# Selective scan: both channel halves of a state in one scan and one product, B spread three states ahead into four buffers, one buffer of gated y

## The diff under test

One scan instruction and one product with C take both halves of a state (1,024 elements). The first decay of each half is set to zero once, ahead of the stage, so that the scan starts anew at the second half. The decay has two buffers in PSUM, delta*u*B has four, and B is spread three states ahead. To make room in PSUM, spread C has one buffer instead of two, and the projection shares its bank with spread B: ScalarE copies the projection to SBUF (`keep_out`), and the next spread of B waits for that copy. Delta times u goes from VectorE to GpSimd, the copy of delta and the gated y have one buffer each.

```diff
-        dbu = sb("dbu", [P, 2, NC, L])
+        dbu = sb("dbu", [P, 4, NC, L])
-        p_da = own.enter_context(nc.psum_tensor("y_p_da", [P, NC, L], F32))
-        p_c = own.enter_context(nc.psum_tensor("y_p_c", [P, 2, L], F32))
-        p_o = own.enter_context(nc.psum_tensor("y_p_o", [P, T, D], F32))
+        p_da = own.enter_context(nc.psum_tensor("y_p_da", [P, 2, NC, L], F32))
+        p_bo = own.enter_context(nc.psum_tensor("y_p_bo", [P, L], F32))
+        p_c = own.enter_context(nc.psum_tensor("y_p_c", [P, L], F32))
+        p_o = p_bo[:].rearrange("p (t d) -> p t d", t=T)
+        OUT_AT = 5
+        AHEAD = 3
+        LAG = 2
...
 # GpSimd
             def batch(b, u, first, after=True):
                 for n in range(NS):
                     pool.wait_ge(b_kept, b * NS + n + 1)
+                    if not (first and n < 4):
+                        pool.wait_ge(h_done, b * NS + n - 3)
+                    nc.gpsimd.tensor_tensor(dbu[:, n % 4], du[:, u], both(bs[:, n % 2]), ALU.mult).then_inc(dbu_done, 1)
+                    if n >= LAG and on_pool(n - LAG):
+                        times_c(b, n - LAG, first)
+                    if n == 10 and after:
+                        step_times_u(b + 1, 1 - u, first)
...
 # TensorE
             def spread_b(b, n, first):
+                if n == OUT_AT + AHEAD + 1 and not first:
+                    pe.wait_ge(o_kept, b)
+                nc.tensor.matmul(p_bo[:], pick[:, n], R["bc"][:, bass.ds(b * L, L)], ...).then_inc(b_done, 1)
             def spread_c(b, n, first):
-                if not (first and n < 2):
+                if not (first and n < 1):
...
+                        pe.wait_ge(*hc_ready(b, n - 1))
             def batch(b, u, first, before=True, after=True):
                 for n in range(NS):
+                    if n + AHEAD < NS or after:
+                        spread_b(b, n + AHEAD, first and n + AHEAD < NS)
                     if n >= 3:
                         gather(b, n - 3, first)
                     elif before:
                         gather(b - 1, NS - 3 + n, False)
                     spread_c(b, n, first)
+                    if n == OUT_AT and before:
+                        project(b - 1, 1 - u, b * NS + OUT_AT + AHEAD + 1)
...
 # ScalarE
+            def keep_out(b, first):
+                act.wait_ge(o_done, b + 1)
+                if not first:
+                    act.wait_ge(o_added, b)
+                nc.scalar.activation(os[:], p_o, ACT.Copy).then_inc(o_kept, 1)
+            def batch(b, u, first, before=True, after=True):
                 for n in range(NS):
                     if n + 1 < NS:
+                        decays(b, u, n + 1, first)
...
+                    if n + AHEAD < NS:
+                        keep_b(b, n + AHEAD, first)
+                    elif after:
+                        keep_b(b + 1, n + AHEAD - NS, False)
                     if n >= 1 and on_pool(n - 1):
                         keep_c(b, n - 1, first)
+                    if n == OUT_AT and before:
+                        keep_out(b - 1, isinstance(b, int) and b == 1)
...
 # VectorE
+            def scan(b, n, first):
+                dve.wait_ge(dbu_done, b * NS + n + 1)
+                if not (first and n < 4):
+                    dve.wait_ge(*hc_ready(b, n - 4))
+                dve.wait_ge(da_done, b * NS + n + 1)
+                nc.vector.tensor_tensor_scan(h[:, n % 4].rearrange("p c t -> p (c t)"),
+                                             p_da[:, n % 2].rearrange("p c t -> p (c t)"),
+                                             dbu[:, n % 4].rearrange("p c t -> p (c t)"), 0.0,
+                                             ALU.mult, ALU.add).then_inc(h_done, 1)
...
+                nc.vector.tensor_tensor(hc[:, n % 4], h[:, n % 4], both(p_c[:]), ALU.mult).then_inc(hc_done, 1)
             def add_out(b):
-                nc.vector.tensor_tensor(rows, rows, p_o[:], ALU.add).then_inc(o_added, 1)
+                nc.vector.tensor_tensor(rows, rows, os[:], ALU.add).then_inc(o_added, 1)
...
-                    if n == 10 and after:
-                        step_times_u(b + 1, 1 - u, first)
```

More of the change, by code:

```diff
@@ L1795, in state_space @@
         opw, dpar = R["opw"], R["dpar"]
-        dl = sb("dl", [P, 2, NC, L])
+        dl = sb("dl", [P, NC, L])
         du = sb("du", [P, 2, NC, L])
         bs = sb("bs", [P, 2, L])
-        dbu = sb("dbu", [P, 2, NC, L])
+        dbu = sb("dbu", [P, 4, NC, L])
         h = sb("h", [P, 4, NC, L])
@@ L1802, in state_space @@
         cs = sb("cs", [P, L])
-        yz = sb("yz", [P, 2, NC, L])
-        p_b = own.enter_context(nc.psum_tensor("y_p_b", [P, L], F32))
-        p_da = own.enter_context(nc.psum_tensor("y_p_da", [P, NC, L], F32))
-        p_c = own.enter_context(nc.psum_tensor("y_p_c", [P, 2, L], F32))
+        yz = sb("yz", [P, NC, L])
+        os = sb("os", [P, T, D])
+        p_da = own.enter_context(nc.psum_tensor("y_p_da", [P, 2, NC, L], F32))
+        p_bo = own.enter_context(nc.psum_tensor("y_p_bo", [P, L], F32))
+        p_c = own.enter_context(nc.psum_tensor("y_p_c", [P, L], F32))
         p_y = own.enter_context(nc.psum_tensor("y_p_y", [P, NC, L], F32))
-        p_o = own.enter_context(nc.psum_tensor("y_p_o", [P, T, D], F32))
-        (du_done, b_done, c_done, b_kept, da_done, dbu_done, h_done, hc_done, y_sum, yu, yz_done, o_done, o_added) = (
+        p_o = p_bo[:].rearrange("p (t d) -> p t d", t=T)
+        (du_done, b_done, c_done, b_kept, da_done, dbu_done, h_done, hc_done, y_sum, yu, yz_done, o_done, o_kept, o_added) = (
             sem(n) for n in ("du_done", "b_done", "c_done", "b_kept", "da_done", "dbu_done", "h_done",
-                             "hc_done", "y_sum", "yu", "yz_done", "o_done", "o_added"))
-        dl_done, c_kept, hc_pool = sem("dl_done"), sem("c_kept"), sem("hc_pool")
+                             "hc_done", "y_sum", "yu", "yz_done", "o_done", "o_kept", "o_added"))
+        dl_done, c_kept, hc_pool, da_zero = sem("dl_done"), sem("c_kept"), sem("hc_pool"), sem("da_zero")
         block = own.enter_context(nc.Block())
-        TILES = NS * NC
         SHARE = 4
+        OUT_AT = 5
+        AHEAD = 3
+        LAG = 2
         def on_pool(n):
@@ L1822, in state_space, with both, hc_ready @@
         K_POOL = sum(on_pool(n) for n in range(NS))
-        HC_DVE = (NS - K_POOL) * NC
-        def hc_ready(b, n, c):
+        def both(x):
+            return x.unsqueeze(1).to_broadcast([P, NC, L])
+        def hc_ready(b, n):
             if n < 0:
@@ L1829, in hc_ready, with step_times_u, batch @@
             if on_pool(n):
-                return hc_pool, (b * K_POOL + n // SHARE) * NC + c + 1
-            return hc_done, b * HC_DVE + sum(not on_pool(m) for m in range(n)) * NC + c + 1
+                return hc_pool, b * K_POOL + n // SHARE + 1
+            return hc_done, b * (NS - K_POOL) + sum(not on_pool(m) for m in range(n)) + 1
         @block.gpsimd
         def _(pool):
+            def step_times_u(b, u, first):
+                tok = bass.ds(b * L, L)
+                if not first:
+                    pool.wait_ge(dbu_done, (b - 1) * NS)
+                nc.gpsimd.tensor_tensor(du[:, u], R["delta"][:, :, tok], R["u"][:, :, tok], ALU.mult).then_inc(du_done, 1)
             def times_c(b, n, first):
                 pool.wait_ge(c_kept, b * K_POOL + n // SHARE + 1)
[L1838 to L1845, removed]
+                pool.wait_ge(h_done, b * NS + n + 1)
+                if not (first and n < 4):
+                    pool.wait_ge(y_sum, b * NS + n - 3)
+                nc.gpsimd.tensor_tensor(hc[:, n % 4], h[:, n % 4], both(cs[:]), ALU.mult).then_inc(hc_pool, 1)
+            def batch(b, u, first, after=True):
                 pool.wait_ge(du_done, b + 1)
@@ L1848, in batch @@
                     pool.wait_ge(b_kept, b * NS + n + 1)
-                    for c in range(NC):
-                        if not (first and n < 2):
[L1851 to L1854, removed]
+                    if not (first and n < 4):
[5 more added lines that the diff above has]
+                        step_times_u(b + 1, 1 - u, first)
+            step_times_u(0, 0, True)
             batch(0, 0, True)
             batch(1, 1, False)
-            with pool.Fori(1, B // 2) as i:
+            with pool.Fori(1, B // 2 - 1) as i:
                 for u in range(2):
                     batch(i * 2 + u, u, False)
+            batch(B - 2, 0, False)
+            batch(B - 1, 1, False, after=False)
         @block.tensor
@@ L1864, in spread_b @@
             def spread_b(b, n, first):
+                if n >= NS:
+                    b, n = b + 1, n - NS
                 if not (first and n == 0):
                     pe.wait_ge(b_kept, b * NS + n)
-                nc.tensor.matmul(p_b[:], pick[:, n], R["bc"][:, bass.ds(b * L, L)], start=True, stop=True).then_inc(b_done, 1)
+                if n == OUT_AT + AHEAD + 1 and not first:
+                    pe.wait_ge(o_kept, b)
```

(126 more changed lines are left out.)

## The computation

```python
deltaA = exp(einsum('bld,dn->bldn', delta, A))
deltaBu = einsum('bld,bln,bld->bldn', delta, B, u)
def step(h, inp):                       # along l
    dA, dBu, Ct = inp
    h = dA * h + dBu
    return h, einsum('bdn,bn->bd', h, Ct)
y = scan(step, h0, ...) + u * D
y = y * silu(res)
out = y @ out_proj_w + residual
```

## Where the time went without the edit

| what | value |
|---|---|
| median of 3 runs | 1626.33 us |
| profiled execution: its own time, its span | 1627.99 us, 1625.6 us |
| stage of the scan, first to last VectorE instruction | 1139.18 to 1616.28 us |
| busy from 1139 to 1618 us (479 us) | VectorE 451.7, GpSimd 408.4, TensorE 348.9, ScalarE 266.0 us |
| granted TensorE clock there | 0.92 of full speed |
| delta times u on VectorE (line 1977) | 8 instructions, 12.4 us |
| gate product on VectorE (line 2009), both factors in SBUF | 16 instructions, mean 1292 ns |
| last add on VectorE (line 2014), one operand in PSUM | 8 instructions, mean 682 ns |
| GpSimd product of 128x1024 in the stage ahead (line 1674) | 2.34 us |

### One profiled run, no edit

How to read it: one execution, slowest core, us unless ns; L and a number is a source line. 1 busy time by engine, 2 the same in 40 slices (tenths; PEclk the granted TensorE clock), 3 DMA queues, 4 the chain that set the end, 5 groups by cost and what they waited for, 6 DMA issues and landing times. The chain is left out here.

```text
span 1625.6 us, 22417 instructions
## 1 busy us (share of the span) xinstructions
PE 1215.0 (75%) x5892; PEld 602.0 (37%) x5892; DVE 1206.9 (74%) x2132; ACT 844.5 (52%) x1287; POOL 770.7 (47%) x674
## 2 busy tenths in 40 slices
PE   5779788888888849970777768965677776776775
PEld 3445312222222219970444348921232332332332
DVE  7668778888888405534767535568899999999996
ACT  3533167777777838860212213476655555555552
POOL 3221274460000000007884270057889888888884
PEclk8789889999999979995778888989789899999998
DMA  3557023241211014442221513210000000000001
GB/s 113 180 159 216 4 71 117 83 133 38 54 51 38 16 41 111 131 123 61 70 69 64 159 48 84 74 37 26 0 1 0 1 1 1 0 0 1 0 1 52
DMA packets 133756, 98.69 MB, mean 61 GB/s; under 512 B 27247, under 2 KB 119873, under 8 KB 133665
## 3 DMA queue, kind: packets, MB, share of 16 engines
q1 hardware_dynamic: 125473, 80.86, 17.1%
q0 software_dynamic: 8192, 16.79, 3.3%
HBM read 48.89 MB, written 40.24 MB: 55 GB/s over the span
## 5 line engine op out<-in xcount | busy, mean ns | idle before, releaser
L1852 POOL TENSOR_TENSOR y_dbu<-y_du,y_bs 128x512 f32<-128x512 f32 x256 | 321.2, 1280 | 60.6 <-ACT y_bs L1932 59.8
L1987 DVE TENSOR_TENSOR_SCAN y_h<-y_p_da,y_dbu 128x512 f32<-128x512 f32 x256 | 298.9, 1207 | 19.4 <-POOL y_dbu L1852 16.9
L664 ACT ACTIVATE pr<-p_st 128x1024 f32<-128x1024 f32 x256 | 259.6, 1024 | 90.0 <-PE p_st L576 85.1
L687 DVE TENSOR_REDUCE nmax_sb<-p_r 128x1 f32<-128x512 f32 x448 | 277.8, 682 | 30.7 <-PE p_r L558 28.3
L1885 PE MATMUL y_p_y<-y_hc,ident_sb 128*128 128x512 f32 x512 | 272.3, 651 | 27.7 <-DVE y_yz L2005 16.2
L1947 ACT ACTIVATE y_p_da<-y_dl,A_neg_sb 128x512 f32<-128x512 f32 x256 | 177.0, 692 | 197.7 <-DVE y_h L1987 197.6
L558 PE MATMUL p_r<-ks_sb,qs_sb 48*128 48x512 bf16 x448 | 133.0, 393 | 50.4 <-DVE nmax_sb L687 39.6
L1885 PEld LDWEIGHTS y_p_y<-y_hc,ident_sb 128*128 128x128 f32 x512 | 100.6, 206 | 128.2 <-issue 66.8
L587 PE MATMUL p_o<-pr,va 128*32 128x512 f32 x1024 | 138.1, 612 | 0.8 <-ACT pr L664 0.4
L503 POOL TENSOR_TENSOR acc_sb<-acc_sb,att 128x512 f32<-128x512 f32 (+1 forms) x8 | 10.1, 1263 | 257.0 <-DMA att<-heads_out 257.0
L576 PE MATMUL p_st<-qs_sb,ks_sb 64*128 64x512 bf16 x512 | 120.6, 387 | 3.5 <-ACT pr L664 3.1
(11 more groups left out here) (283 smaller groups left out, 2100.3 us busy)
## 6 DMA issues: line engine op xcount, KB each, us to landing
a_table<-zeros_sb SPq DMA_DIRECT2D x1, 7168.0 KB, 32.0
axs<-a_table SPq DMA_DIRECT2D x28, 256.0 KB, 2.9
a_answers<-ay SPq DMA_DIRECT2D x28, 256.0 KB, 2.4
bw_sb<-in_L_ffn_gate_up_proj SPq DMA_DIRECT2D x1, 4096.0 KB, 13.9
q_parts<-qk_p SPq DMA_DIRECT2D x8, 384.0 KB, 2.6
k_parts<-qk_p SPq DMA_DIRECT2D x8, 384.0 KB, 3.3
qs_sb<-q_parts SPq DMA_DIRECT2D x32, 96.0 KB
ks_sb<-k_parts SPq DMA_DIRECT2D x32, 96.0 KB
```

The costliest lines, as they stand in the source:

```text
L664: nc.scalar.activation(pr[:, w % 2, 2 * x:2 * x + 2], p_st[:, x], ACT.Exp).then_inc(exp_done, 1)
L687: nc.vector.tensor_reduce(nmax[:, t, h:h + 1], p_r[:, bank("max", n)], AX.X, ALU.max, negate=True).then_inc(max_done, 1)
L1852: nc.gpsimd.tensor_tensor(dbu[:, n % 2, c], du[:, u, c], bs[:, n % 2], ALU.mult).then_inc(dbu_done, 1)
L1987: nc.vector.tensor_tensor_scan(h[:, n % 4, c], p_da[:, c], dbu[:, n % 2, c], 0.0, ALU.mult, ALU.add).then_inc(h_done, 1)
```

## Forecast, written ahead of the run

The prediction took the stage to be bound by VectorE, busy 452 of its 479 us. From 1626 us it took 40 of gain, added 47 for the chain and what follows and 3 for start and end: 1636 us, range 1604 to 1660.

## Timing with the edit

New time over old: 1.0169, so slower.

The changed kernel takes 1653.77 us (median of 4 runs, 1651.36 to 1655.77) against 1626.07 us before: 1.0169 times as long, 95% interval 1.0151 to 1.0187. It is slower by 27.7 us.

What follows compares the result with a forecast made beforehand.

Steps and rivals of the forecast that it cites:

- The chain at state 5: From the end of scan 5, in seven batches: GpSimd starts product 5 at 6.7 us, scan 8 at 11.7, not 6.7.
- The work taken off VectorE: VectorE's instructions: less work there, part of a gain of about 5 us a batch, 40 us in all.
- Fused instructions: VectorE's scans and products: one instruction in place of two saves about 0.06 us, 1.7 us in a batch of 28.
- delta times u on GpSimd: Moving this product takes 1.6 us a batch off VectorE; GpSimd takes 2.4 us for it.
- the dearer last add: VectorE's last add, now with both operands in SBUF, may cost 0.6 us more, like the gate product.
- the four buffers could hide up to 2.4 us of idle: Scans' waits for delta*u*B: four buffers could hide up to 2.4 us, within a gain of about 5 us a batch.
- GpSimd staying behind after the chain: GpSimd, with delta times u, stays behind for one or two waits more; chain included, 6.5 to 7 us a batch, 47 us.
- The start and the end: Stage's start and end, with du first on GpSimd and the extra copy last: 2 to 3 us added.
- The sum: Whole kernel: 1626 - 40 + 47 + 3 = 1636 us; slower 0.60, same 0.09, faster 0.31.
- GpSimd has too much to do: Rival: GpSimd's work sets the pace; moving the projection leaves the time within 5 us of 1654 us. No chance given.
- Whole-state instructions are too coarse: Rival on the fused instructions: moving the projection leaves the time within 5 us of 1654 us. No chance given.
- TensorE's clock fell: Rival: a lower TensorE clock explains the slower kernel; the prediction as given states no size or chance for it.

## Afterwards

### Why the prediction was right in its direction and too small

**The main cause.** The changed kernel is 27.7 us slower mainly because of where one copy stands in ScalarE's list. The projection now shares a PSUM bank with spread B, so ScalarE must copy it out, and that copy was put at state 5, ahead of the decays of state 7 and ahead of the copy of C that GpSimd needs for product 5 (its product with C in state 5). ScalarE stands still 3.35 us there until the projection is done; scan 7 then waits 2.4 us for its decays and scan 8 another 2.4 us for delta*u*B, which stands behind product 5 in GpSimd's list. That happens in seven batches. With the projection moved from state 5 to state 6, one constant and no other change, the kernel took 1628.97 us in place of 1653.77: 24.8 us came back, and the idle time before scans fell by as much (67.0 to 42.1 us). The constant moves the projection in TensorE's list too; that ScalarE's list is what counts is read from the trace, where the decays of state 7, whose buffer was free at 1347.8 us, started at 1352.13, right behind the copy. Moving the copy alone was not tried. The Trainium skill, page "PSUM — Partial Sum Buffer", section "Engine vs sequencer instructions", states that the queues of ScalarE, VectorE and GpSimd are strict FIFO; the trace agrees, with a copy of C whose input was ready at 1349.8 us and which started at 1353.83.

**The chain at state 5: right in size.** The prediction followed the steps from the end of scan 5 through the projection and its copy, and put GpSimd's product 5 at 6.7 us and scan 8 at 11.7 us behind it. Measured in the seven batches: 6.7 to 6.9 us and 11.4 to 11.7 us. It said 5 us of idle a batch, and 4.8 were there, though half of it stood before scan 7, where the decays were late, which it had only as a part of the chain. Some luck is in the match: the spread of C started 0.5 us after the product it waits for, since TensorE was still adding up earlier products, and the other steps came out a little shorter (ScalarE's copies and decays 2.8 us from start to end, where 3.1 were counted).

**The work taken off VectorE: about right.** Fused instructions, delta times u on GpSimd and the dearer last add were to save 2.7 us a batch, 21.6 in all; VectorE's busy time between first and last scan fell by 25.3 us (444.75 to 419.42). Two parts were off, and the first outweighs the second: the fused gate product fell from 20.1 to 10.5 us, which was not counted, and the last add rose from 5.5 to 12.8, by 7.3 where about 5 were counted.

**The step that failed: "the four buffers could hide up to 2.4 us of idle".** The prediction took it that four buffers of delta*u*B would let GpSimd run so far ahead that the scans' old waits for it vanish, and booked this as gained in full, 19 us of the 40. In fact the waits came back, and larger. Idle between first and last scan went from 17.0 to 61.5 us; 33.8 of these are the chain at state 5, and 27.7 stand elsewhere, where 12 were forecast (47 us for the chain and what follows it, less seven times 5). The 12 were for GpSimd staying behind after the chain, with delta times u in its list, and the wait before scan 12, which follows that, is near it: 14.0 us (3.4 before the change). The others were to be gone, but before scan 0 of a batch there are 8.2 us (6.0 before; the stage's first scan is left out of both). Scan 12 of one batch, the kernel before and then the changed one:

```profile
1359.16 2.34 DVE L1987 TENSOR_TENSOR_SCAN y_h<-y_p_da,y_dbu 128x512 f32<-128x512 f32 x2 [0.69 <-POOL y_dbu L1852]
```

```profile
1374.94 2.29 DVE L2014 TENSOR_TENSOR_SCAN y_h<-y_p_da,y_dbu 128x1024 f32<-128x1024 f32 x1 [1.80 <-POOL y_dbu L1862]
```

Four buffers give GpSimd a lead on VectorE, but its list has a product with C every fourth state, and that can't start before the copy of C. With one buffer of spread C instead of two, TensorE makes it only when the product before it is done, and ScalarE then copied B first. In the changed kernel, for the product of state 13, with no projection near (ScalarE, GpSimd, VectorE):

```profile
1382.35 0.60 ACT L1960 ACTIVATE y_bs<-y_p_bo 128x512 f32<-128x512 f32 x1 [0.48 <-PE y_p_bo L1887]
1382.85 0.59 ACT L1966 ACTIVATE y_cs<-y_p_c 128x512 f32<-128x512 f32 x1
```

```profile
1383.51 2.36 POOL L1854 TENSOR_TENSOR y_hc<-y_h,y_cs 128x1024 f32<-128x1024 f32 x1 [1.82 <-ACT y_cs L1966]
```

```profile
1388.40 2.29 DVE L2014 TENSOR_TENSOR_SCAN y_h<-y_p_da,y_dbu 128x1024 f32<-128x1024 f32 x1 [1.25 <-POOL y_dbu L1862]
```

GpSimd waits 1.82 us and the scan three states later, scan 0 of the next batch, 1.25. With the copy of C put ahead of that of B, and nothing else changed, the waits before scans 12 and 0 (22.2 us, again without the stage's first scan) fell to 8.2 and the kernel took 1644.70 us, 9.1 less; with the projection at state 6 as well, 1620.42. Before scan 12 delta times u has a part too, since it stands at state 10 of GpSimd's list: with it back on VectorE that wait fell from 14.0 to 1.1 us, while the one before scan 0 stayed (8.7). That the single buffer of spread C is the rest of it is argued from the code: giving it a second one was not tried.

**The start and the end: too small.** 2 to 3 us were forecast, for delta times u first on GpSimd and the extra copy last; 6.4 were measured. At the end it is 1.8: the copy takes 0.6, TensorE began the sum of the last three states 1.4 us after the end of the last scan, where before it began 0.5 us ahead of it, and the projection gave 1.0 back (2.69 us, 3.68 before). At the start it is 4.6. Before the first scan ScalarE now makes three copies of B, the third behind GpSimd's first delta*u*B, and only then loads its table and computes decays:

```profile
1146.54 0.60 ACT L1960 ACTIVATE y_bs<-y_p_bo 128x512 f32<-128x512 f32 x1 [1.88 <-POOL y_dbu L1862]
1147.16 1.28 ACT L1952 ACT_TABLE_LOAD   x1
1148.45 2.52 ACT L1952 ACTIVATE y_p_da<-y_dl,A_neg_sb 128x511 f32<-128x511 f32 x4
```

That start was read from the trace and not tested alone. With delta times u back on VectorE the first scan came 7.6 us after the stage's first instructions in place of 8.2, so its move to GpSimd makes about 0.6 of the 4.6.

**The sum.** Forecast was +10: 21.6 of work saved, 28 more idle (47 less 19), 3 at the ends. Measured: 25.3 saved, 44.6 more idle, 6.4 at the ends, 25.6 in all; the rest lies ahead of the stage. There the runs scatter by some microseconds: the first scan came at 1149.89 us in the changed kernel and at 1145.61 with the projection moved, with the same instructions ahead of it.

**The rivals.** "GpSimd has too much to do": with the projection at state 6 and the copy of C ahead of that of B, GpSimd had the same work and the kernel took 1620.42 us, 33.4 less. With delta times u back on VectorE, GpSimd had 21.5 us less and the kernel took 1659.44 us, 5.7 more; GpSimd's idle time in front of its products rose from 88.1 to 103.2 us. "Whole-state instructions are too coarse": the kernel of 1620.42 us has the same fused instructions and is 15.2 us shorter than before from first to last scan. "TensorE's clock fell": from first to last scan the granted clock was 0.88 of full speed, 0.93 before, a mix of its two levels, 1.2 and 2.4 GHz. Behind a wait of 3.4 us for a product, four matmuls of the sum took 3.62 us in place of 1.88 (the clock was 0.50 there, the lower level), which fits the 0.5 us by which the spread of C came late. With the copy of C ahead and the projection still at state 5, the clock was 0.91 and the waits before scans 7 and 8 were still 29.0 us of 33.8, so the clock is not the main cause; what it costs was not tested alone.

### What to carry to other kernels

When a buffer is given up to make room for another, look at what now has to be copied out, and where that copy stands in the list of its engine: an instruction that waits holds back everything behind it, urgent or not. Place a copy that waits long behind those that others wait for; here one state was worth 24.8 us. More buffers for one product give a lead only as far as nothing else in the same list waits for a late input: here the scan of state 12 waited 14.0 us in all with four buffers, where it had waited 3.4 with two.

### What the runs showed of the hardware

In these traces VectorE and GpSimd exclude each other when a VectorE instruction has both inputs in SBUF, and whichever comes second waits for the instruction of the other to end. First the changed kernel, where VectorE's gate product (the gating of a batch's sum) started 0.12 us ahead of GpSimd's instruction; then, as VectorE's line and GpSimd's, the kernel with the projection at state 6 and the copy of C first, where GpSimd's started 0.51 us ahead.

```profile
1337.74 1.24 DVE L2037 TENSOR_TENSOR y_yz<-y_yz,g_sb 128x1024 f32<-128x1024 f32 x1
```

```profile
1325.32 2.92 DVE L2037 TENSOR_TENSOR y_yz<-y_yz,g_sb 128x1024 f32<-128x1024 f32 x1
```

```profile
1324.81 7.94 POOL L1862 TENSOR_TENSOR y_dbu<-y_du,y_bs 128x1024 f32<-128x1024 f32 x3
```

The same product takes 1.24 us when it comes first; the four GpSimd instructions that begin at 1337.86 then take 10.25 us, where four undisturbed ones take 9.30. Second in line it takes 2.92: GpSimd's instruction, at 2.36 us, ends at 1327.2, and 1.1 us later the product is done, at 1328.2. The scans and the products with C, which have one input in PSUM, show nothing of it: 2.25 to 2.29 and 1.19 to 1.22 us throughout. The Trainium skill, page "SBUF — State Buffer", section "SBUF: two separate sides", states this as an exclusive lock on a port pair, for a VectorE instruction with two SBUF inputs too; the trace agrees. It fits three numbers here: delta times u at 2.9 us back on VectorE, where its first, ahead of all GpSimd work of the stage, took 1.23; the last add at 1.6 us with both operands in SBUF (0.68 with one in PSUM), where the very last, with GpSimd done, took 0.69; and the 11.5 us that the gate product took back when GpSimd's instructions came sooner.
